# Context matmuls of a unit in one stretch instead of two, with a ring of 12 heads of exponentials

### What is the reference?

```python
nodes = {-1: inputs}                      # 16 batches, 256 positions, 128 channels
for c in range(6):
    q = ew[c, 0] * (nodes[in_q] @ We[eq] + be[eq])
    k = ew[c, 1] * (nodes[in_k] @ We[ek] + be[ek])
    v = ew[c, 2] * (nodes[in_v] @ We[ev] + be[ev])
    o = _mha(q, k, v, Wq[c], Wk[c], Wv[c], Wo[c])   # 8 heads of 16 channels, softmax over 256 keys
    nodes[c] = act_w[c] * o + q
```

### What was edited?

The context matmuls of a unit all stand in slot 3 of step u+6 (32 matmul instructions behind one wait instead of 16 in slot 3 and 16 in slot 6). The exponentials of a unit then live longer, so their buffer is a ring of 12 heads instead of 8. The values' projection and its eviction by ScalarE move from slot 4 to slot 6. On VectorE the context's transposition, reciprocals and normalization move from slots 4, 5, 6 to slots 5, 6, 7, and the transposition back from slot 7 to slot 0 of the next step. The order in which the two PSUM banks of the projections are handed out swaps the last two jobs.

```diff
--- before.py
+++ after.py
@@ -34,6 +34,7 @@
 A_BANKS, J_BANKS = 2, 2
 BEHIND = (LAST_STEP + 1, 0)
 SLOTS = 5
+RING = 12
 
 
 def edges():
@@ -591,7 +592,7 @@
         qs = [sb(f"qs{i}", [STACK + SHIFT, HEADS, SEQ], BF16) for i in range(SLOTS)]
         parts = {j: [sb(f"{n}_parts{i}", [P, 3, SEQ], BF16) for i in range(2)] for j, n in (("qh", "q"), ("k", "k"))}
         rest = {"qh": sb("q_rest", [P, SEQ]), "k": sb("k_rest", [P, SEQ])}
-        probs = sb("probs", [P, HEADS, TILES * SEQ])
+        probs = sb("probs", [P, RING, TILES * SEQ])
         neg_max = [sb(f"neg_max{i}", [P, HEADS, TILES]) for i in range(2)]
         max_rest = sb("max_rest", [P, HEADS * TILES])
         max_parts = sb("max_parts", [P, SHIFT, HEADS * TILES], BF16)
@@ -607,7 +608,7 @@
         bank_j = [ps(f"bank_j{i}", [P, 512]) for i in range(J_BANKS)]
 
 
-        JOBS = {"q": 0, "k": 0, "o": N_LAG, "m": M_LAG, "v": V_LAG, "qh": 0}
+        JOBS = {"q": 0, "k": 0, "o": N_LAG, "m": M_LAG, "qh": 0, "v": V_LAG}
         ORDER = list(JOBS)
         TENSOR = {"qh": 0, "k": 1}
         STACKED = {"qh": qs, "k": ks}
@@ -700,17 +701,19 @@
                                        start=True, stop=True)
             ins.then_inc(b_written, 1)
 
-        def pe_values(pe, u, half):
-            if half == 0 and u >= 1:
+        def pe_values(pe, u):
+            if u >= 1:
                 pe.wait_ge(ctx_turned, u)
             pe.wait_ge(drained["v"], u + 1)
-            pe.wait_ge(exp_done, HEADS * u + HALF * (half + 1))
-            for t in range(TILES):
-                for j in range(HALF):
-                    h = HALF * half + j
-                    ins = nc.tensor.matmul(bank_c[32 * j:32 * j + 32, half * SEQ:(half + 1) * SEQ],
-                                           values[u % SLOTS][:, t, HEAD[h], :], probs[:, h, t * SEQ:(t + 1) * SEQ],
-                                           start=(t == 0), stop=(t == TILES - 1), skip_group_check=True)
+            pe.wait_ge(exp_done, HEADS * (u + 1))
+            for half in range(2):
+                for t in range(TILES):
+                    for j in range(HALF):
+                        h = HALF * half + j
+                        ins = nc.tensor.matmul(bank_c[32 * j:32 * j + 32, half * SEQ:(half + 1) * SEQ],
+                                               values[u % SLOTS][:, t, HEAD[h], :],
+                                               probs[:, (HEADS * u + h) % RING, t * SEQ:(t + 1) * SEQ],
+                                               start=(t == 0), stop=(t == TILES - 1), skip_group_check=True)
             ins.then_inc(pv_done, 1)
 
         def pe_shift_rows(pe, s):
@@ -744,21 +747,20 @@
                     if exists(m):
                         pe_shift_rows(pe, s)
                     if exists(e):
-                        pe_values(pe, e, 1)
-                if h == 4 and exists(w):
-                    pe_projection(pe, "v", s)
+                        pe_values(pe, e)
                 if h == 5 and exists(p):
                     pe_projection(pe, "qh", s)
-                if h == 6 and exists(b):
-                    pe_values(pe, b, 0)
+                if h == 6 and exists(w):
+                    pe_projection(pe, "v", s)
 
 
 
         def act_exp(act, u, h):
             act.wait_ge(b_written, HEADS * u + h + 1)
-            if u >= 1:
-                act.wait_ge(pv_done, 2 * u + h // HALF - 1)
-            nc.scalar.activation(probs[:, h, :], bank_b[h % 2][:, :], ACT.Exp).then_inc(exp_done, 1)
+            n = HEADS * u + h
+            if n >= RING:
+                act.wait_ge(pv_done, (n - RING) // HEADS + 1)
+            nc.scalar.activation(probs[:, n % RING, :], bank_b[h % 2][:, :], ACT.Exp).then_inc(exp_done, 1)
 
         def act_evict(act, job, u):
             act.wait_ge(written[job], u + 1)
@@ -774,7 +776,7 @@
         def act_values(act, u):
             act.wait_ge(written["v"], u + 1)
             if u >= SLOTS:
-                act.wait_ge(pv_done, 2 * (u - SLOTS) + 2)
+                act.wait_ge(pv_done, u - SLOTS + 1)
             nc.scalar.copy(values[u % SLOTS][:, :, :, 0:DH], bank_of("v", u)[:, 0:SEQ].rearrange("p (t h e) -> p t h e", t=TILES, h=HEADS)
                            ).then_inc(drained["v"], 1)
 
@@ -805,10 +807,10 @@
                     act_shift_rows(act, m)
                 if h == 4 and exists(m):
                     send_shift_rows(act, m)
-                if h == 4 and exists(w):
-                    act_values(act, w)
                 if h == 5 and exists(p):
                     act_evict(act, "qh", p)
+                if h == 6 and exists(w):
+                    act_values(act, w)
 
 
 
@@ -821,7 +823,7 @@
                                     negate=True).then_inc(a_drained, 1)
 
         def dve_turn(dve, u):
-            dve.wait_ge(pv_done, 2 * u + 2)
+            dve.wait_ge(pv_done, u + 1)
             nc.vector.transpose(ctx_q[:, :, :, :].rearrange("p a n c -> p (a n c)"), bank_c[:, :]).then_inc(ctx_turned, 1)
 
         def dve_reciprocals(dve, u):
@@ -853,14 +855,14 @@
                     dve_max(dve, a, h)
                 if h == 3 and exists(f):
                     dve_residual(dve, f)
-                if h == 4 and exists(e):
+                if h == 0 and exists(f):
+                    dve_turn_back(dve, f)
+                if h == 5 and exists(e):
                     dve_turn(dve, e)
-                if h == 5 and exists(e):
+                if h == 6 and exists(e):
                     dve_reciprocals(dve, e)
-                if h == 6 and exists(e):
+                if h == 7 and exists(e):
                     dve_normalize(dve, e)
-                if h == 7 and exists(e):
-                    dve_turn_back(dve, e)
```

### Where does the old version spend its time?

How to read it: one execution, slowest core, us unless ns; L and a number is a source line. 1 busy time by engine, 2 the same in 40 slices (tenths; PEclk the granted TensorE clock), 3 DMA queues, 4 the chain that set the end, 5 groups by cost and what they waited for, 6 DMA issues and landing times.

```text
span 981.2 us, 23637 instructions
## 1 busy us (share of the span) xinstructions
PE 882.8 (90%) x7677; PEld 583.0 (59%) x7677; DVE 788.8 (80%) x1765; ACT 642.0 (65%) x1470; POOL 685.8 (70%) x1213
## 2 busy tenths in 40 slices
PE   5697649999999999999999999999999999998720
PEld 3344536666666666666666666666666666665420
DVE  6988347888888888888888888888888888887676
ACT  4274526777777777777777777777777776775545
POOL 7460287777777777777777777777777777773155
PEclk9899689999999999999999999999999999999955
DMA  7000097777777777777777877777777787784002
GB/s 209 28 1 0 20 275 231 230 229 226 229 225 230 230 227 230 230 232 225 234 228 218 243 213 244 225 231 221 228 235 225 219 240 211 228 238 140 3 0 86
DMA packets 226054, 186.78 MB, mean 190 GB/s; under 512 B 18298, under 2 KB 204302, under 8 KB 225934
## 3 DMA queue, kind: packets, MB, share of 16 engines
q1 hardware_dynamic: 221038, 184.10, 63.3%
q10 hardware_dynamic: 4896, 1.18, 0.6%
HBM read 93.87 MB, written 90.18 MB: 188 GB/s over the span
## 4 chain that ended last, share of the span: by engine, by line
PE 75%; DMA 3%; DVE 3%; POOL 3%; ACT 2%; issue 1%; SPq 0%; ACTq 0%; POOLq 0%; DVEq 0%
PE bank_c L711 19%; PE bank_a L687 18%; PE bank_b L699 17%; PE bank_j L727 4%; PE bank_j L665 4%; PE bank_j L663 4%; PE bank_j L673 4%; PE bank_j L668 4%; DMA qs<-max_rows 3%; PE bank_j L720 2%; ACT node L193 1%; DVE na_stats L147 1%; POOL nb_inv L178 1%; ACT probs L761 0%; DVE nb_stats L147 0%
## 5 line engine op out<-in xcount | busy, mean ns | idle before, releaser
L820 DVE TENSOR_REDUCE neg_max<-bank_a 128x2 f32<-128x512 f32 x768 | 506.7, 672 | 148.9 <-PE bank_a L687 148.6
L761 ACT ACTIVATE probs<-bank_b 128x512 f32<-128x512 f32 x768 | 452.2, 601 | 209.0 <-PE bank_b L699 207.7
L687 PE MATMUL bank_a<-ks,qs 112*128 112x256 bf16 x1536 | 297.8, 275 | 7.6 <-DMA qs<-parts_scratch 5.2
L699 PE MATMUL bank_b<-qs,ks 115*128 115x256 bf16 x1536 | 294.9, 273 | 7.7 <-DMA qs<-max_rows 5.4
L687 PEld LDWEIGHTS bank_a<-ks,qs 112*128 112x128 bf16 x1536 | 134.0, 98 | 147.8 <-DVE neg_max L820 42.4
L711 PE MATMUL bank_c<-probs,values 128*32 128x256 f32 x3072 | 205.6, 385 | 0.1
L699 PEld LDWEIGHTS bank_b<-qs,ks 115*128 115x128 bf16 x1536 | 148.0, 98 | 35.1 <-DMA qs<-max_rows 9.4
L874 POOL TENSOR_TENSOR q_parts<-q_rest,zeros 128x256 bf16<-128x256 f32 x96 | 70.1, 730 | 95.3 <-ACT q_rest L771 95.3
L711 PEld LDWEIGHTS bank_c<-probs,values 128*32 128x32 f32 x3072 | 80.4, 109 | 61.0 <-issue 20.3
L874 POOL TENSOR_TENSOR k_parts<-k_rest,zeros 128x256 bf16<-128x256 f32 x96 | 70.0, 729 | 44.2 <-ACT k_rest L769 44.2
L878 POOL TENSOR_TENSOR q_parts<-q_rest,zeros 128x256 bf16<-128x256 f32 x96 | 69.8, 727 | 7.5
(11 more groups left out here) (135 smaller groups left out, 1056.6 us busy)
## 6 DMA issues: line engine op xcount, KB each, us to landing
ks<-parts_scratch SPq DMA_DIRECT2D x96, 448.0 KB, 3.9
qs<-parts_scratch SPq DMA_DIRECT2D x96, 448.0 KB, 3.9
parts_scratch<-k_parts SPq DMA_DIRECT2D x192, 192.0 KB, 2.4
parts_scratch<-q_parts SPq DMA_DIRECT2D x192, 192.0 KB, 2.4
parts_scratch<-k_parts SPq DMA_DIRECT2D x96, 64.0 KB, 2.4
parts_scratch<-q_parts SPq DMA_DIRECT2D x96, 64.0 KB, 2.4
x<-in_L_attn_u SPq DMA_DIRECT2D x8, 256.0 KB, 6.7
out<-node SPq DMA_DIRECT2D x8, 256.0 KB, 2.4
```

The source lines that it names most:

```text
L687: ins = nc.tensor.matmul(bank_a[:, n % A_BANKS, t, :], q_[0:STACK, head, t * P:(t + 1) * P], k_[0:STACK, head, :], start=True, stop=True)
L699: ins = nc.tensor.matmul(bank_b[h % 2][:, t * SEQ:(t + 1) * SEQ], k_[:, HEAD[h], t * P:(t + 1) * P], q_[:, HEAD[h], :], start=True, stop=True)
L761: nc.scalar.activation(probs[:, h, :], bank_b[h % 2][:, :], ACT.Exp).then_inc(exp_done, 1)
L820: nc.vector.tensor_reduce(neg_max[u % 2][:, HEAD[h], :], bank_a[:, n % A_BANKS], axis=AX.X, op=ALU.max, negate=True).then_inc(a_drained, 1)
```

### How fast was the old version?

| what | value |
|---|---|
| the profiled execution, its own time | 983.03 us |
| its span | 981.2 us |
| PE busy | 882.8 us (90%), 200 to 800 us: over 99.6% of the time, granted clock 1.00 |
| DVE busy | 788.8 us (80%), about 85% from 200 to 800 us |
| ACT busy | 642.0 us (65%), about 71% from 200 to 800 us |
| POOL busy | 685.8 us (70%), about 78% from 200 to 800 us |
| chain of waits, PE's share | 75% of the span |
| PE L711, the context matmuls | 19% of the chain of waits |
| PE L687 and L699, the scores | 18% and 17% of the chain of waits |
| DVE L820, a maximum | 768 of 672 ns each |
| ACT L761, an exponential | 768 of 601 ns each |

### What was predicted before the run?

The prediction took TensorE's list and a four-engine loop as equally binding; the new loop, 1.15 + 0.86 + (2.74 - 0.28) + 4.25 = 8.72 us, is 0.58 us longer, 54 us over about 93 steps: 1033 us, range 1005 to 1052 us.

### Did it help?

The edit cost 5.6% of the run time.

The changed kernel takes 1035.82 us (median; 1034.97 to 1037.82) against 980.37 us of the kernel before in the same comparison: a ratio of 1.0565, 95% interval 1.0544 to 1.0586. It is slower by 55 us.

The account below looks back on a forecast made before the run.

Parts of the forecast that it names:

- The loop had no slack: Four-engine loop from one transposition of the maxima to the next: 8.14 us in a step of 8.12 to 8.14 us.
- TensorE as equally bound: TensorE's own list of work, busy over 99% of the time, also takes the 8.12 to 8.14 us of a step.
- the 0.14 us: Transposition of the maxima: its wait behind GpSimd's last split, claimed as only 0.14 us.
- 1.15 + 0.86: Transposition to slot 4's scores: 1.15 us before, plus 0.86 us for slot 6's half of the context matmuls.
- 2.46 us: Slot 4's start to GpSimd's split of the queries: 2.74 us, less 0.28 us for the values' eviction leaving ScalarE.
- something holds it that stays: ScalarE ahead of the values' eviction: 0.27 us idle without a releaser, just after the maxima's transfer is issued, would stay.
- The GpSimd part: From GpSimd's split of the queries through the split of the next maxima to the next transposition: 4.25 us.
- VectorE costs nothing more: VectorE's later slots would fit into the longer step and add no time.
- The saving on TensorE: Context matmuls in one stretch pay the switch in and out once: an estimated 0.1 to 0.25 us less per step.
- the other side: Unseen loop slack, queries handed over sooner by ScalarE, 0.25 us a step saved: about 957 us; chance of faster 0.09.

### Why was the prediction right?

**What set the time.** The main cause of the loss is a loop of dependences through four engines that the change made longer. In each step TensorE transposes the row maxima, projects the queries two slots later, ScalarE evicts them, GpSimd splits them into three parts and then, in its program order, splits the maxima of the next step, without which TensorE can't do its next transposition. The change put the second half of the context matmuls between the transposition and the projection. The step went from 8.15 to 8.70 us. With GpSimd's order changed so that the maxima don't stand behind the queries, and nothing else, 50 of 68 steps fell to 8.25 to 8.37 us; with the long stretch moved behind the queries' projection, the step fell to 8.25 us and the kernel from 1035.8 to 992.1 us; with the context matmuls alone put back in two stretches it took 989.3 us. The first of these edits gave the kernel only some 13 of its 55 us back (1022.5 us). In the other steps TensorE waited for the transfer of the maxima, a second loop that the long stretch makes longer too and that the prediction didn't have.

**The loop had no slack before.** The prediction said that the loop took 8.14 us in a step of 8.12 to 8.14 us. That held, and was shown: the kernel before, with the maxima's split taken out from behind the queries' split, took 971.2 us instead of 980 to 983 us, at 8.08 instead of 8.11 us in most steps and 8.15 us on average. The prediction read TensorE as equally bound, and that is right within 1%. One reading was off. It took the 0.14 us between GpSimd's last split and the transposition for the size of the wait. It is the time from the one's end to the other's start that stands in the changed kernel too, where TensorE certainly waits. What TensorE lost by waiting there was less: 0.21 us of its idle time of 0.24 us stay when GpSimd has long been done.

**The terms of the new loop.** Predicted 1.15 + 0.86 = 2.01 us to slot 4's scores, measured 2.01 (in the changed kernel's timeline, 522.72 to 524.73 us). From there to GpSimd's split of the queries 2.46 us were predicted and 2.43 measured (527.16 - 524.73): the projection comes 0.45 us sooner, but ScalarE gives only 0.31 back. As the prediction said, something holds it that stays: its next exponential starts at 526.21 with 0.24 us of idle time that has no releaser, as the values' eviction did before. Both stand right behind the issue of the maxima's transfer; that the issue is the reason was not tested. The GpSimd part was taken as 4.25 us and measured 4.24. The sum was 8.72 and is 8.68 to 8.70 us; over 93 steps that gave 54 us, and 55 were measured.

**VectorE costs nothing more.** The prediction held that VectorE's later slots fit into the longer step. For this kernel that is true: with the transposition of the context cut from 0.72 to 0.25 us the kernel took 1038.2 us, no less. It is not true in general: with the stretch behind the queries' projection the same cut took the kernel from 992.1 to 970.2 us, and in quiet steps with the maxima split early TensorE waited 0.42 us a step for VectorE. The long GpSimd loop hid it.

**The saving on TensorE was there, and was worth nothing.** An estimated 0.1 to 0.25 us a step was given for paying the switch into and out of the narrow matmuls once. With its waits taken out, TensorE's list with one stretch behind the transposition of the maxima takes 7.83 us, and with two stretches 8.08 us, so about 0.25 us less, the upper end of the estimate. The 7.83 us are worked out and not run: 8.25 us less 0.42 us of waiting, and 8.68 us less 0.85 us in the changed kernel itself. But the step was set by the loop of 8.68 us, in which the stretch had become 0.87 us longer. The saving depends on the place: with the long stretch behind the queries' projection the list takes 8.01 us, only 0.07 us less than with two. The Trainium skill ("TensorEngine Tiling (Array Packing)", section "Key Properties") states that a change of the tiling mode drains TensorE. The trace agrees in so far as the weight load behind a stretch comes after 0.41 us of idle time on the load path in both kernels. The 957 us that the prediction named for the other side need this saving and no loop over 7.9 us a step. The fastest kernel with one stretch, with most of VectorE's transposition left out and the stretch out of the loop, took 970.2 us; by an estimate from it, a list of 7.83 instead of 8.01 us over 93 steps would give some 953 us, but no run got rid of all three waits with the stretch in that place.

### What carries over to other kernels?

An engine that is busy over 99% of the time may still be in step with a loop of dependences as long as its own list. Add up the loop, from an instruction to the same instruction one step later through all the engines it passes, before work is moved: what is put into the loop costs its full length, even when the same engine loses that work elsewhere. On engines that work in order, the loop can pass through pieces of work that have nothing to do with each other (here the queries' split ahead of the maxima's), and then the cheapest cure is to swap them; that alone made the kernel before 1.2% faster. Look for the next loop, too: in the changed kernel the same swap gave back only 13 of 55 us, since a transfer and VectorE's work stood right behind.

What a merge of two pieces of work saves depends on what they stand next to. Read it from start to start in the new place, with the waits taken out, and not from another placement.

### What did the runs show of the hardware?

In the changed kernel with GpSimd's order edited, the scores that wait for the maxima's transfer of 12 KB started between 2.7 and 5.5 us after its issue within one execution. In the changed kernel itself they started 2.7 to 3.3 us after it.

Behind the issue of that transfer ScalarE stood idle for 0.25 us on average before its next instruction (17.3 us in 69 steps of the changed kernel). Ahead of the transposition of the maxima, whose weights are 48 columns wide, the load path of TensorE stood idle for 0.21 us even when its input had been ready for 1.3 us; such a gap is easily taken for a wait.

The way into the narrow context matmuls cost TensorE 0.14 us more behind a float32 projection (0.57 us from start to start) than the way from there into scores (0.43 us).

A transposition on VectorE of 64 columns takes 0.25 us against 0.72 us for 512, so that a cut to an eighth left a third of the time.
